# DLRM tower: Gram products in quarters between the products of single tables, and a reordered last step

### Which function is being tuned?

```python
combined = concatenate([dense_features[:, None, :], sparse_features], axis=1)   # [2048, 27, 128]
interactions = einsum('bnd,bmd->bnm', combined, combined)
flat = interactions[:, TRIU_I, TRIU_J]                     # 351 pairs
h = concatenate([dense_features, flat, dense_features], axis=1)   # [2048, 607]
h = maximum(h @ W_top1 + b_top1, 0.0)                      # 512
h = maximum(h @ W_top2 + b_top2, 0.0)                      # 256
y = h @ W_top3                                             # 1
```

### What was edited?

In the loop, the products of the first lot (two pieces of two tables) and the Gram products of the last step's side 1 (two halves before) now alternate by single tables and by quarters: table 0 of piece 0, quarter 0, table 1 of piece 0, quarter 1, and the same with piece 1 and quarters 2 and 3. In the tail, each quarter of the last Gram products is followed by one of the four blocks of layer 1 of side 0; layer 2 of side 0 is cut in two around the transposes of side 1's pairs; and the bias of layer 2 of side 1 is put into its PSUM bank by a TensorE product with the identity, ahead of the layer's own products, where VectorE added it behind them.

```diff
@@ -302,26 +302,32 @@
         @block.tensor
         def _(pe):
-            def hot_piece(i, n):
+            def hot_piece(i, n, tables=None):
                 lot, chunks = PIECES[n]
-                k, count = visit(i, "hot", 0, lot)
-                begun = n > 0 and PIECES[n - 1][0] == lot
+                count = len(LOTS[lot])
+                k, before = visit(i, "hot", 0, lot)
+                tables = range(count) if tables is None else tables
+                begun = tables[0] > 0 or n > 0 and PIECES[n - 1][0] == lot
                 if not begun:
-                    wait(pe, bankT_free[k], count)
-                pe.wait_ge(onehot_ready, i * NP + (n + 1))
-                for t, h in enumerate(LOTS[lot]):
+                    wait(pe, bankT_free[k], before)
+                if tables[0] == 0:
+                    pe.wait_ge(onehot_ready, i * NP + (n + 1))
+                for t in tables:
+                    h = LOTS[lot][t]
                     if isinstance(i, int) and i == 0:
                         pe.wait_ge(split_ready, h + 1)
                     o = bankT[k][:, t * SB:(t + 1) * SB]
                     for m, c in enumerate(chunks):
-                        at = (m * len(LOTS[lot]) + t) * SB
+                        at = (m * count + t) * SB
                         for x in range(2):
                             last = nc.tensor.matmul(o, table[h][x][:, c, :], onehot[n % RING][:, at:at + SB],
                                                     start=not begun, stop=c == CH[h] - 1 and x == 1,
                                                     skip_group_check=True)
                             begun = True
-                last.then_inc(onehot_used, 1)
+                if tables[-1] == count - 1:
+                    last.then_inc(onehot_used, 1)
             def hot_lot(i, lot):
                 for n in range(NP):
@@ -336,21 +342,21 @@
                     last = nc.tensor.transpose(bankT[k][:, n * P:(n + 1) * P], rows[side][:, slot, :], ident[:, :])
                 last.then_inc(bankT_full[k], 1)
-            def products(i, side, half):
-                if half == 0:
+            def products(i, side, share, shares=2):
+                if share == 0:
                     upto = visits(i).index(("hot", 0, NL - 1) if side == 0 else ("cold", 1, NG - 1))
                     for k in range(NT):
                         pe.wait_ge(bankT_free[k], i * PER_STEP[k] + BANK[:upto + 1].count(k))
                     wait(pe, square_ready, i * SIDES + side)
                 x = featT[side]
-                for g in range(half * S // 2, (half + 1) * S // 2):
+                for g in range(share * S // shares, (share + 1) * S // shares):
                     for a in range(P // S):
                         at = (a * S + g) * N
                         last = nc.tensor.matmul(gram[a * S:(a + 1) * S, g, 0:N - 1], x[:, at:at + S],
                                                 x[:, at + 1:at + N], start=True, stop=True)
-                if half == 1:
+                if share == shares - 1:
                     last.then_inc(gram_full, 1)
             def transpose_pairs(i, side):
@@ -393,40 +399,47 @@
                                                pairs[side][:, c * P:(c + 1) * P], ident[:, :])
                 last.then_inc(pairsT_full, 1)
-            def last_layer1(i, side):
-                if side == 0:
-                    pe.wait_ge(denseT_ready, i + 1)
-                    pe.wait_ge(y_ready, i + 1)
-                pe.wait_ge(pairsT_ready, i * SIDES + (side + 1))
+            def last_layer1(i, side, m):
+                if m == 0:
+                    if side == 0:
+                        pe.wait_ge(denseT_ready, i + 1)
+                        pe.wait_ge(y_ready, i + 1)
+                    pe.wait_ge(pairsT_ready, i * SIDES + (side + 1))
                 b = slice(side * P, (side + 1) * P)
-                for m in range(M1):
-                    if m > 1:
-                        pe.wait_ge(last_hid1_ready, side * M1 + (m - 1))
-                    o, w = last_hidden1_at(side, m), slice(m * P, (m + 1) * P)
-                    nc.tensor.matmul(o, wd[:, w], denseT[:, b], start=True, stop=False)
-                    for c in range(C):
-                        last = nc.tensor.matmul(o, wp[:, c, w], pairsT[:, c, b], start=False, stop=c == C - 1)
-                    last.then_inc(last_hid1_full, 1)
-            def last_layer2(side):
-                for c in range(M1):
+                if m > 1:
+                    pe.wait_ge(last_hid1_ready, side * M1 + (m - 1))
+                o, w = last_hidden1_at(side, m), slice(m * P, (m + 1) * P)
+                nc.tensor.matmul(o, wd[:, w], denseT[:, b], start=True, stop=False)
+                for c in range(C):
+                    last = nc.tensor.matmul(o, wp[:, c, w], pairsT[:, c, b], start=False, stop=c == C - 1)
+                last.then_inc(last_hid1_full, 1)
+            def last_bias():
+                pe.wait_ge(pairsT_ready, (STEPS - 1) * SIDES + 1)
+                nc.tensor.matmul(bankT[0][:, 0:H2], ident[:, :], b2s[:, :], start=True, stop=False,
+                                 skip_group_check=True)
+            def last_layer2(side, terms):
+                for c in terms:
                     pe.wait_ge(last_hid1_ready, side * M1 + (c + 1))
                     last = nc.tensor.matmul(bankT[2 - 2 * side][:, 0:H2], hid1[:, c, side * P:(side + 1) * P],
-                                            w2s[:, c, :], start=c == 0, stop=c == M1 - 1)
-                last.then_inc(last_hid2_full, 1)
+                                            w2s[:, c, :], start=side == 0 and c == 0, stop=c == M1 - 1,
+                                            skip_group_check=True)
+                if M1 - 1 in terms:
+                    last.then_inc(last_hid2_full, 1)
             def step(i, first=False):
                 b = i - 1
-                hot_piece(i, 0)
-                if not first:
-                    products(b, 1, 0)
-                hot_piece(i, 1)
-                if not first:
-                    products(b, 1, 1)
+                for quarter in range(4):
+                    hot_piece(i, quarter // 2, [quarter % 2])
+                    if not first:
+                        products(b, 1, quarter, 4)
                 transpose_group(i, 0, 0)
                 hot_lot(i, 1)
                 transpose_group(i, 0, 1)
@@ -472,13 +485,17 @@
                 step(i)
             last = STEPS - 1
             last_pairs(last, 0)
-            products(last, 1, 0)
-            products(last, 1, 1)
-            last_layer1(last, 0)
+            for m in range(M1):
+                products(last, 1, m, M1)
+                last_layer1(last, 0, m)
+            last_layer2(0, range(M1 // 2))
             last_pairs(last, 1)
-            last_layer2(0)
-            last_layer1(last, 1)
-            last_layer2(1)
+            last_layer2(0, range(M1 // 2, M1))
+            last_bias()
+            for m in range(M1):
+                last_layer1(last, 1, m)
+            last_layer2(1, range(M1))
         @block.scalar
         def _(act):
@@ -674,8 +691,10 @@
             def last_results(i, side):
                 dve.wait_ge(last_hid2_full, side + 1)
                 units = bankT[2 - 2 * side][:, 0:H2]
-                nc.vector.tensor_tensor(units, units, b2s[:, :], ALU.add).then_inc(biased, 1)
-                dve.wait_ge(biased, i + side + 1)
+                if side == 0:
+                    nc.vector.tensor_tensor(units, units, b2s[:, :], ALU.add).then_inc(biased, 1)
+                    dve.wait_ge(biased, i + 1)
                 last = nc.vector.scalar_tensor_tensor(weighed[:, side, :], units, 0.0, w3s[:, :], ALU.max, ALU.mult,
                                                       accum_out=y_col[:, i, side:side + 1])
                 if side == SIDES - 1:
```

### Where does the old version spend its time?

How to read it: one execution, slowest core, us unless ns; L and a number is a source line. 1 busy time by engine, 2 the same in 40 slices (tenths; PEclk the granted TensorE clock), 3 DMA queues, 4 the chain that set the end, 5 groups by cost and what they waited for, 6 DMA issues and landing times.

```text
span 367.3 us, 13404 instructions
## 1 busy us (share of the span) xinstructions
PE 332.6 (91%) x6048; PEld 303.3 (83%) x6048; DVE 223.5 (61%) x277; ACT 164.6 (45%) x261; POOL 257.8 (70%) x280
## 2 busy tenths in 40 slices
PE   0496887999999999999999999999999999999795
PEld 0495877998899978988899978988899978988594
DVE  3999946914788348934698347934698347910321
ACT  3899332743145432554245432654245441644321
POOL 6777777777777777777777777777777777777200
PEclk9999899999999999999999999999999999999989
DMA  6997233331343226332444214322343214111000
GB/s 221 376 383 237 81 94 92 95 97 57 74 108 104 64 57 105 98 83 64 78 109 100 71 51 105 103 79 64 77 107 102 71 51 51 56 50 53 27 4 0
DMA packets 19235, 35.81 MB, mean 98 GB/s; under 512 B 6672, under 2 KB 9104, under 8 KB 19216
## 3 DMA queue, kind: packets, MB, share of 16 engines
q0 software_dynamic: 8704, 17.84, 18.8%
q1 hardware_dynamic: 10512, 17.72, 16.4%
HBM read 35.53 MB, written 0.01 MB: 97 GB/s over the span
## 4 chain that ended last, share of the span: by engine, by line
POOL 61%; issue 21%; PE 15%; DMA 1%; ACT 1%; DVE 0%; DVEq 0%
POOL rows L298 61%; PE bankT L320 5%; PE gram L351 3%; PE bankH L373 1%; PE bankH L382 1%; PE bankT L336 1%; PE bankT L416 1%; PE bankH L409 1%; PE gram L409 1%; ACT featT L506 1%; DMA rows<-in_tbl,idx 1%; DMA idx<-in_cold_ids 1%; PE bankH L371 1%; PE bankH L407 0%; ACT featT L518 0%
## 5 line engine op out<-in xcount | busy, mean ns | idle before, releaser
L298 POOL DMA_INDIRECT rows<-in_tbl,idx x272 | 256.9, 945 | 84.3 <-issue 82.6
L645 DVE TENSOR_TENSOR onehot<-ids_wide,row_no 128x2048 fp32r<-128x2048 int32 (+1 forms) x72 | 170.3, 2400 | 66.4 <-PE bankT L320 60.7
L320 PE MATMUL bankT<-onehot,table_high 128*128 128x256 f32 x608 | 154.4, 293 | 15.8 <-DVE table_low L628 13.9
L320 PE MATMUL bankT<-onehot,table_low 128*128 128x256 f32 x608 | 149.9, 286 | 1.0 <-issue 1.0
L320 PEld LDWEIGHTS bankT<-onehot,table_high 128*128 128x128 f32 x608 | 118.0, 194 | 18.0 <-issue 15.6
L320 PEld LDWEIGHTS bankT<-onehot,table_low 128*128 128x128 f32 x608 | 118.2, 194 | 0.0
L506 ACT COPY featT<-bankT 128x512 f32<-128x512 f32 (+1 forms) x80 | 83.3, 1091 | 41.9 <-PE bankT L336 41.9
L518 ACT COPY featT<-bankT 128x256 f32<-128x256 f32 (+1 forms) x80 | 44.0, 671 | 102.7 <-PE gram L351 51.6
L351 PEld LDWEIGHTS gram<-featT 128*32 128x32 f32 x4096 | 45.9, 110 | 23.7 <-issue 19.6
L351 PE MATMUL gram<-featT 128*32 128x26 f32 x4096 | 56.0, 195 | 10.1 <-issue 5.7
L651 DVE STREAM_TRANSPOSE arena<-gram 128x832 f32<-128x832 f32 x16 | 16.8, 1049 | 61.0 <-PE gram L351 61.0
(11 more groups left out here) (42 smaller groups left out, 101.0 us busy)
## 6 DMA issues: line engine op xcount, KB each, us to landing
ids_wide<-in_hot_ids SPq DMA_DIRECT2D x32, 256.0 KB, 3.4
rows<-in_tbl,idx POOLq DMA_INDIRECT x272, 2.8
arena<-in_tbl SPq DMA_DIRECT2D x7, 512.0 KB, 6.3
arena<-in_tbl SPq DMA_DIRECT2D x2, 640.0 KB, 6.2
dense_in<-in_dense SPq DMA_DIRECT2D x8, 128.0 KB, 2.4
ids_wide<-in_hot_ids SPq DMA_DIRECT2D x8, 128.0 KB
wp<-in_w_pairs SPq DMA_DIRECT2D x1, 768.0 KB, 6.8
w2s<-in_w SPq DMA_DIRECT2D x1, 512.0 KB, 7.1
```

The costliest lines, as they stand in the source:

```text
L298: nc.gpsimd.indirect_dma_start(rows[side][:, slot, :], None, cold[slot][:, :], bass.IndirectOffsetOnAxis(ap=idx[:, i * SIDES + side, slot: ...
L320: last = nc.tensor.matmul(o, table[h][x][:, c, :], onehot[n % RING][:, at:at + SB], start=not begun, stop=c == CH[h] - 1 and x == 1, skip_ ...
L645: nc.vector.tensor_tensor(made, given, row_no_of(h0, chunks).broadcast_to(shape), ALU.is_equal)\
```

### How long did it take before?

| | |
|---|---|
| median of 3 runs | 371.6 us (369.01 to 372.91) |
| profiled execution, its own time | 369.11 us |
| its span in the profile | 367.3 us |
| mean granted TensorE clock | 0.99 of full speed |
| TensorE matmul busy | 332.6 us (91%), 6048 instructions |
| TensorE weight load busy | 303.3 us (83%) |
| VectorE busy | 223.5 us (61%) |
| ScalarE busy | 164.6 us (45%) |
| GpSimd busy | 257.8 us (70%), 280 instructions |

### What happened to the run time?

New time over old: 1.0067, so slower.

| | before | after |
|---|---|---|
| median | 371.44 us (20 runs) | 374.93 us (20 runs) |
| ratio after to before | | 1.0067, 95% interval 1.0039 to 1.0096 |
| profiled execution, its own time | 369.11 us | 376.45 us |
| its span | 367.3 us | 374.6 us |

The kernel became slower by 0.7%, about 2.5 us, and at 374.9 us it lies above the forecast range. The ratio leaves out the slow executions, those more than 1.5% above the fastest of their kernel (7 of the 20 after, the profiled one among them, and 1 of the 20 before), so it is smaller than the 3.5 us between the medians.

What follows compares the result with a forecast made beforehand. The gathers on GpSimd were taken to set the loop's end, with TensorE just level, and TensorE to set the tail. Loop even, 0.95 us before layer 1 of side 1 and 0.46 behind: 1.4 less, 370.2 us, range 368.3 to 372.4.

Steps and rivals of the forecast that it cites:

- the gain in the tail: Tail, TensorE's path: layer 1 of side 1 starts about 0.95 us earlier, and VectorE's addition leaves the path; 1.4 us less.
- I take the loop as even: Loop: two added switches, 0.4 us more per step, set against two weight-load pauses of about 0.16 us that go.
- The slack is 0.8 us.: Loop: TensorE is just level with the gathers; a loss there counts only after 0.8 us of slack is used up.
- The switches cost 0.4 us and the pauses give it back.: Loop, per step: starts about 0.1 us late on each side of two new switches; two pauses of about 0.16 us go.
- The strongest rival in the prediction: Loop: switches cost 0.4 us over seven steps, pauses stay; 2.8 less 0.8 slack against 1.4 gained, 372.2 us; no separate chance.
- the stop for issue: Tail, Gram products of side 1: with layer 1 of side 0 between quarters, 0.3 us of the 2.00 us stop remains.

### Why was the prediction wrong?

The forecast was 370.2 us (368.3 to 372.4), 1.4 us less than before, with the loop even and the gain in the tail. Measured were 374.93 us, a loss of 0.67%, about 2.5 us. The step that failed is "I take the loop as even": a wait for ScalarE was put at nothing, and the stops for issue in the bursts of Gram products were taken to shrink, where they grew. The tail gained, by about two thirds of what was forecast.

**The main cause is in the loop.** With the new loop alone, and the tail of before, the kernel is 1.7% slower (0.9 to 2.5); with the new tail alone it is 0.24% faster (between 0.6% faster and 0.1% slower). In the loop two things are added, and in the profile of the changed kernel, an execution of 376.45 us, TensorE ends the loop 8.2 us later than before (the last transpose of side 0's Gram products starts at 350.89 instead of 342.67 us), while the last gather starts at 342.3 instead of 341.8 us:

- *A wait of 0.66 to 0.72 us in each step*, for ScalarE's last copies into featT, which take 1.5 us. One piece of table products (1.9 us) covered them before; one table's share (1.0 us) does not. It lengthens TensorE's period without stops from 41.2 to 41.85 us, 3.9 us over the six periods from step 1 to 7. The prediction left it out altogether: it counted the switches between table products and Gram products, and did not ask what the products ahead of the first Gram product had been covering.
- *Stops for issue inside the short bursts*, with TensorE's clock at its lower level of 1.2 GHz for about 3.4 us behind two of them. With the lower clock they take 6.7 us of the six periods, where stops and waits for gathers took 2.8 before (and 5.2 in the profile with the loop of before and the new tail, so executions of one loop differ by some of this). In step 2 of the changed kernel the third quarter takes 3.6 us where 0.75 to 0.95 is usual, and the period is 46.12 us. All four profiles with four separate quarters have a long stop in step 2 and a period there of 46.1 to 48.4 us; the four with two halves have 41.2 to 42.6.

**The lower clock is not what sets the changed kernel apart.** Its mean granted clock over 20 executions is 0.991, and that of the kernel with the new tail alone over 12 is 0.992. Two executions of the changed kernel had a clock of 1.000, and they still took 370.87 and 371.34 us (a third, at 0.999, took 375.04), where the one of the new tail alone at 0.999 took 368.04. So a loss of about 3 us is there almost without a drop of the clock. That is near the 3.9 us of the wait less the 0.8 us that TensorE had spent waiting for gathers, but so few executions do not settle the size.

**How the two share the loss is not settled.** With the wait in each step and two halves (tail of before) the ratio is 1.000 (0.996 to 1.005): that profile has no stop in steps 2 to 7, and the mean granted clock is 0.993 against 0.988 for before, so in it less time in stops made up for the wait. With four quarters and the wait covered (tail of before) it is 1.006 (1.002 to 1.011), and TensorE's period between stops is again 41.2 us, so that loss is stops and lower clock: the mean granted clock over its executions is 0.981. With both it is the 1.7% above, from four executions, or 0.9% by the changed kernel's 1.0067 over the 0.9976 of the new tail, an estimate. The two meet at the gathers: these take 42.5 us a step, so TensorE catches up 1.3 us a step at a period of 41.2, and 0.6 us at 41.85. Stops early in the loop are paid out of that, and the wait takes half of it away. The intervals are too wide to show that the sum is more than its parts.

**"The slack is 0.8 us."** That was TensorE's waits for gathers in the profiled execution, and it was the right size for it: what is added beyond 0.8 us comes out at the end. It was set against the switches alone, and 3.9 us of waits for ScalarE do not fit into it. What is left at the end depends on the stops of an execution: TensorE's period and the gathers' give the room for both, 2.8 us over the six periods before, of which stops had taken 2.0.

**"The switches cost 0.4 us and the pauses give it back."** The sum held between stops: with four quarters and no wait, the undisturbed period is 41.18 to 41.23 us, that of before. The strongest rival in the prediction, switches at 0.4 us in seven steps (2.8 us in all) with the pauses staying, came to 372.2 us, 0.6 us more than before; the loss was larger and had another cause.

**The tail.** Forecast were 1.4 us, of which 0.95 up to layer 1 of side 1 and 0.46 behind it. From the first of the last Gram products to layer 1 of side 1 it took 11.35 us instead of 11.68, 0.33 less, and from there to the end 9.2 instead of 9.8, 0.6 less. One mis-sized term is the stop for issue: 0.3 us of the 2.00 was to remain, and 1.0 to 1.3 do.

```profile
361.34 0.25 PE L357 MATMUL gram<-featT 128*32 128x26 f32 x4 [1.26 <-issue]
```

A term put at nothing is the switches of the tail: a quarter and a block of layer 1 take 1.76 us from one quarter's start to the next, where 64 Gram products (0.62, at the pace of the 149 that took 1.44 us before) and a block (0.90) make 1.52, so about 0.2 us for each of the four, an estimate. The step missed on the other side is the clock: before, it fell to its lower level behind that stop, and now it does not (a window of 1 us of the tail before and one after; the third figure from the end is the granted clock, 0.50 and 1.00).

```profile
350.00:351.00 1.00, 1.00 (x60) 0.94 (x51) 0.14 (x1) 0.00 (x0) 0.00 (x0) 0.50 0.08 16
```

```profile
362.00:363.00 1.00, 1.00 (x10) 0.95 (x9) 0.90 (x3) 0.29 (x1) 0.00 (x0) 1.00 0.00 0
```

With the new tail alone the gain was 0.24% of 371 us, 0.9 us, with an interval that holds zero; the traces agree that there is one: from the first of the last Gram products to the end it is 20.5 to 21.1 us in the four profiles with the new tail and 21.2 to 21.9 in the six with the tail of before.

The Trainium skill, "Runtime: NRT & Kernel Launch", section "Instruction fetch mechanics", says that instructions stream to an engine in blocks and that the fetch is mostly hidden, since an engine issues more slowly than they arrive. The stops here would fit bursts for which that does not hold: a quarter's 64 products and 64 weight loads go by in 0.75 us, 6 ns each, where a table product and its load take 120 ns, 60 each. By that page's 256 instructions to a block, two quarters use up one, an estimate. That the stops are fetches is argued; the traces say only "issue". The same page says that a taken branch breaks sequential prefetch. The loop jumps back ahead of each of steps 2 to 7, and in the profiles with four quarters only step 2 has the long stop every time, so the jump alone does not explain it.

**What stays open.** Why bursts of 64 stop for longer than bursts of 128 is not settled. It is not the id loads: held back until the Gram products were done, they left the stop in step 2 in place, and the kernel with quarters became slower still (1.032), for which no reason was found, while the one with halves stayed at 1.000. Nor is it one fixed place reached too soon: cutting only the second half gave 1.001 and only the first 1.003, without the long stop in step 2 but with others in steps 6 and 3. In step 2 the kernels before and after the change stop at the same place, behind 162 and 161 of the 256 Gram instructions; it is the length that differs. Quarters in a loop without gathers, and a shift of the instructions' placement alone, were not tried.

### What carries over to other kernels?

Before products are moved ahead of others, find what the others cover: an operand that is ready in the profile may be ready only because of 1.9 us of work that the change takes away. Where two engines run level, compare their periods step by step: the faster one's lead per step is what stops and waits share, and its wait at the end is what they left of it. A new wait has to fit into that. Cut a dense burst of very short instructions into smaller ones only after looking where it stops for issue: here one stop grew from about 1.6 to 2.8 us and others moved.

### What did the runs show of the hardware that was not expected?

TensorE's clock fell from 2.4 to 1.2 GHz behind a stop for issue in a stretch that was otherwise full. In the changed kernel a quarter's instructions came one by one from 100.5 us on; the granted clock read 0.95 at 102 to 103 us, 0.50 in the next three windows of 1 us and 0.84 in the one behind them; table products then started 0.21 us apart instead of 0.12. The Trainium skill, "TensorE: Matmul & The Clock Gate", Part 1, describes these two levels and calls the half rate the one of an idle array; the trace agrees with the levels, at 0.50 and 1.00. Not every stop did it: 94 instructions spread over 2.56 us in the kernel before left the clock at 1.00.

A wait can come with a gain: the kernel whose first half was started early waited about 0.67 us in each step, and its profile was the only one without a stop for issue in steps 2 to 7. Its mean granted clock over ten executions was 0.993, the highest of all, and its ratio 1.000. That the wait brought this about is not shown.
